# Reordering the set-up of the first graph layer, and moving the pairs' negated means to GpSimd

## What was changed

Statements change places on VectorE, ScalarE and TensorE, and the negated means of the pairs of tiles (spans 4 to 9) move from VectorE to GpSimd. On VectorE the first span's lo part now stands ahead of the third tile's negated mean and the fourth tile's statistics, the gate columns' lo part ahead of these statistics and of two lo parts, and the copy of a_sa's columns behind the statistics. On TensorE the turning of the score weights and the first product stand ahead of the third transposition, the product of the score weights ahead of the fourth, and three matmuls that keep the engine busy ahead of the turning of the vectors' rows. On ScalarE the gate columns are copied after the second tile is centred, and the first unit's hi part stands behind the fourth span's. The number of operations is the same.

```diff
--- before.py
+++ after.py
@@ -434,15 +434,33 @@
                 nc.gpsimd.tensor_tensor(w0_lo[:, :, c, cols], w0_raw[:, :, c, cols],
                                         w0_hi[:, :, c, cols].bitcast(f32), ALU.subtract).then_inc(ready, 1)
 
+            def pair_minus_mean(s):
+
+                j0, j1 = SPANS[s]
+                pool.wait_ge(mv_ready, j1)
+                nc.gpsimd.tensor_scalar(neg_mean[:, j0:j1], mean_var[:, j0:j1, 0], -1.0, None, ALU.mult
+                                        ).then_inc(neg_ready, 1)
+
             weights_lo(1, 1, slice(0, D), gcn_lo_ready)
             pair_rstd(0)
             pair_rstd(1)
+            pair_minus_mean(GT)
             weights_lo(3, 0, slice(0, DX), sa_lo_ready)
             load_adj_quarter(0, 0)
-            for r in range(2, PAIRED):
-                pair_rstd(r)
-                if r % 2 == 1:
-                    load_adj_quarter(0, r // 2)
+            pair_rstd(2)
+            pair_minus_mean(GT + 1)
+            pair_rstd(3)
+            load_adj_quarter(0, 1)
+            pair_minus_mean(GT + 2)
+            pair_rstd(4)
+            pair_minus_mean(GT + 3)
+            pair_minus_mean(GT + 4)
+            pair_rstd(5)
+            load_adj_quarter(0, 2)
+            pair_rstd(6)
+            pair_minus_mean(GT + 5)
+            pair_rstd(7)
+            load_adj_quarter(0, 3)
             pool.wait_ge(vec_loaded, 64)
             nc.gpsimd.tensor_scalar(bias_bc[:, :], bias_bc[:, :], 0.5, None, ALU.add).then_inc(xbias_ready, 1)
             pool.wait_ge(xbias_ready, 1)
@@ -528,22 +546,22 @@
             nc.scalar.copy(w0_hi[:, :, 1, 0:D], w0_raw[:, :, 1, 0:D]).then_inc(wsplit_hi, 1)
             relu_span(0)
             centre_span(1)
-            centre_span(2)
-            relu_span(1)
             act.wait_ge(cols_ready, 1)
             nc.scalar.copy(w0_hi[:, :, 1, D:DE], w0_raw[:, :, 1, D:DE]).then_inc(wsplit_hi, 1)
-            relu_span(2)
-            centre_span(3)
+            relu_span(1)
+            centre_span(2)
             act.wait_ge(w_turned_done, 1)
             nc.scalar.copy(w_turned[:, :, :, :], ps[:, 0, :].rearrange("p (e k c) -> p e k c", e=KD, k=KD)
                            ).then_inc(w_turned_ready, 1)
+            centre_span(3)
+            relu_span(2)
             act.wait_ge(w_sa_loaded, 16)
             nc.scalar.copy(w0_hi[:, :, 0, 0:DX], w0_raw[:, :, 0, 0:DX]).then_inc(wsplit_hi, 1)
-            unit_hi(0, 1)
-            relu_span(3)
             act.wait_ge(u_done, 1)
             nc.scalar.copy(w0_hi[:, :, 0, DX:DE], ps[:, 1, 0:2 * KD].rearrange("p (k s) -> p k s", k=KD)
                            ).then_inc(wsplit_hi, 1)
+            relu_span(3)
+            unit_hi(0, 1)
             centre_span(4)
             unit_hi(1, 1)
             unit_hi(2, 1)
@@ -832,53 +850,57 @@
             nc.vector.tensor_copy(w0_raw[:, :, 1, D:DE].rearrange("p k (s c) -> p c s k", s=2),
                                   ps[:, 5, 0:4 * KD].rearrange("p (c s k) -> p c s k", c=2, s=2)
                                   ).then_inc(cols_ready, 1)
-            nc.vector.tensor_copy(a_cols[:, :, :].rearrange("p k s -> p s k"),
-                                  ps[:, 5, 4 * KD:6 * KD].rearrange("p (s k) -> p s k", s=2)).then_inc(a_cols_ready, 1)
+            relu_span_lo(0)
             minus_mean(2)
-            tile_stats(3, 4)
-            relu_span_lo(0)
-            minus_mean(3)
-            relu_span_lo(1)
             dve.wait_ge(wsplit_hi, 2)
             nc.vector.tensor_tensor(w0_lo[:, :, 1, D:DE], w0_raw[:, :, 1, D:DE], w0_hi[:, :, 1, D:DE].bitcast(f32),
                                     ALU.subtract).then_inc(gate_lo_ready, 1)
+            tile_stats(3, 4)
+            nc.vector.tensor_copy(a_cols[:, :, :].rearrange("p k s -> p s k"),
+                                  ps[:, 5, 4 * KD:6 * KD].rearrange("p (s k) -> p s k", s=2)).then_inc(a_cols_ready, 1)
+            minus_mean(3)
+            relu_span_lo(1)
+            tile_stats(4, 6)
             relu_span_lo(2)
-            tile_stats(4, 6)
             tile_stats(6, 7)
-            minus_mean(4)
-            tile_stats(7, 8)
             relu_span_lo(3)
-            minus_mean(5)
             unit_lo(0, 1)
             dve.wait_ge(wsplit_hi, 4)
             nc.vector.tensor_tensor(w0_lo[:, :, 0, DX:DE], ps[:, 1, 0:2 * KD].rearrange("p (k s) -> p k s", k=KD),
                                     w0_hi[:, :, 0, DX:DE].bitcast(f32), ALU.subtract).then_inc(u_lo_ready, 1)
-            tile_stats(8, 9)
+            tile_stats(7, 8)
             unit_lo(1, 1)
             unit_lo(2, 1)
+            unit_lo(3, 1)
+            tile_stats(8, 9)
+            unit_lo(0, 0)
+            relu_span_lo(4)
+            unit_lo(1, 0)
             tile_stats(9, 10)
-            unit_lo(3, 1)
-            relu_span_lo(4)
-            unit_lo(0, 0)
-            unit_lo(1, 0)
-            minus_mean(6)
-            tile_stats(10, 11)
             unit_lo(2, 0)
             unit_lo(3, 0)
+            relu_span_lo(5)
+            tile_stats(10, 11)
+            tile_lo(4)
             tile_stats(11, 12)
-            for r in range(2, PAIRED):
-                if r + 3 < len(SPANS):
-                    relu_span_lo(r + 3)
-                tile_lo(2 * r)
-                if r + 5 < len(SPANS):
-                    minus_mean(r + 5)
-                if r == 5:
-                    score_columns(0, GT)
-                if r + 4 < PAIRED:
-                    tile_stats(2 * r + 8, 2 * r + 9)
-                tile_lo(2 * r + 1)
-                if r + 4 < PAIRED:
-                    tile_stats(2 * r + 9, 2 * r + 10)
+            tile_lo(5)
+            relu_span_lo(6)
+            tile_stats(12, 13)
+            tile_lo(6)
+            tile_stats(13, 14)
+            tile_lo(7)
+            tile_stats(14, 15)
+            relu_span_lo(7)
+            tile_lo(8)
+            tile_stats(15, 16)
+            tile_lo(9)
+            relu_span_lo(8)
+            score_columns(0, GT)
+            tile_lo(10)
+            tile_lo(11)
+            relu_span_lo(9)
+            for j in range(12, NT):
+                tile_lo(j)
             score_columns(GT, NT)
 
             def leaky_relu(b, p):
@@ -1317,15 +1339,15 @@
 
             keep_warm(7)
             transpose_span(0)
+            keep_warm(3)
             turn_rows()
-            keep_warm(3)
             transpose_span(1)
             keep_warm(1)
-            transpose_span(2)
             turn_score_weights()
             unit(0, 1)
+            transpose_span(2)
+            score_weights()
             transpose_span(3)
-            score_weights()
             unit(1, 1)
             unit(2, 1)
             unit(3, 1)
```

## The computation

```python
def _layernorm(x, axis=-1, eps=1e-05):
    m = jnp.mean(x, axis=axis, keepdims=True)
    v = jnp.var(x, axis=axis, keepdims=True)
    return (x - m) / jnp.sqrt(v + eps)

def _L0_gnn_ref(x, adj_a, adj_b, W_sa, a_sa, W_gcnb, b_gcnb, Wa, ba, Wb, bb):
    type_sum_a = adj_a @ x
    type_sum_b = adj_b @ x
    attn_a = jax.nn.sigmoid(jnp.concatenate([type_sum_a, x], axis=1) @ Wa.T + ba)
    attn_b = jax.nn.sigmoid(jnp.concatenate([type_sum_b, x], axis=1) @ Wb.T + bb)
    h = x @ W_sa
    Hd = h.shape[1]
    s_left = h @ a_sa[0, :Hd]
    s_right = h @ a_sa[0, Hd:]
    scores = s_left[:, None] + s_right[None, :]
    e = jnp.where(adj_a != 0, jnp.exp(-jax.nn.leaky_relu(scores, 0.01)), 0.0)
    attn = e / (jnp.sum(e, axis=1, keepdims=True) + 1e-05)
    x_a = attn @ h
    x_b = adj_b @ (x @ W_gcnb) + b_gcnb
    return jax.nn.sigmoid(attn_a * x_a + attn_b * x_b)

h = jnp.maximum(_layernorm(x, axis=-1), 0.0)
x = x + _L0_gnn_ref(h, adj, adj, ...)
h = jnp.maximum(_layernorm(x, axis=-1), 0.0)
x = x + _L1_gnn_ref(h, adj, ...)      # h1 = h @ edge_w, softmax(h1 @ h1.T under adj) @ (h @ weight), node weights, bias
```

## The kernel as it stood

| | |
|---|---|
| median of 3 runs | 381.08 us (380.06 to 381.47) |
| the profiled execution | 380.6 us, span 378.9 us |
| granted TensorE clock | 1.00 of full speed |
| TensorE busy | 372.3 us (98% of the span) |
| VectorE busy | 313.2 us (83%) |
| ScalarE busy | 264.3 us (70%) |
| GpSimd busy | 83.9 us (22%) |
| TensorE's share of the chain that ended last | 92% |

### Its profile

One profiled execution on the slowest core, in us unless ns is written; L12 is line 12 of the kernel. 1 busy time (PEld: TensorE's weight loads), 2 busy tenths in 40 slices (PEclk: granted clock), 3 DMA queues, 4 the chain that ended last, 5 costly groups with the idle time before them and its releaser, 6 DMA issues.

```text
span 378.9 us, 7615 instructions
## 1 busy us (share of the span) xinstructions
PE 372.3 (98%) x2885; PEld 357.3 (94%) x2885; DVE 313.2 (83%) x636; ACT 264.3 (70%) x416; POOL 83.9 (22%) x92
## 2 busy tenths in 40 slices
PE   7999999999999999999999999999999999999996
PEld 3999999999999999999988989999999999999996
DVE  5985899988998799879799779868999976766762
ACT  5875988886968697868266667656567766666771
POOL 4640000010001005000103700011211222345563
PEclk9999999999999999999999999999999999999999
DMA  7963255433344343000070056444345432312001
GB/s 237 286 181 104 80 143 166 143 111 112 112 112 111 111 111 112 0 0 2 0 248 18 2 152 203 146 147 123 108 138 150 151 93 78 80 51 55 16 17 42
DMA packets 21710, 40.26 MB, mean 106 GB/s; under 512 B 2072, under 2 KB 9008, under 8 KB 21680
## 3 DMA queue, kind: packets, MB, share of 16 engines
q1 hardware_dynamic: 12936, 22.82, 19.5%
q0 software_dynamic: 8448, 16.78, 15.3%
q10 hardware_dynamic: 296, 0.27, 0.2%
HBM read 37.76 MB, written 2.10 MB: 105 GB/s over the span
## 4 chain that ended last, share of the span: by engine, by line
PE 92%; DMA 3%; DVE 2%; issue 1%; ACT 1%; SPq 0%
PE ps L320 16%; PE ps L1368 8%; PE ps L1354 8%; PE ps L1353 8%; PE ps L1370 8%; PE ps L1369 8%; PE ps L1483 8%; PE ps L1485 8%; PE ps L1484 8%; PE ps L1467 3%; PE ps L1277 2%; PE ps L1288 2%; PE ps L1285 2%; DMA mask_t<-in_adj_t_dram 1%; DMA x_sb<-in_x_dram 1%
## 5 line engine op out<-in xcount | busy, mean ns | idle before, releaser
L1483 PE MATMUL ps<-s_hi,pt_hi 128*128 128x258 f32 x256 | 75.2, 294 | 0.1
L1368 PE MATMUL ps<-ab_hi,e_hi 128*128 128x258 f32 x256 | 72.4, 283 | 0.0
L1485 PE MATMUL ps<-s_hi,pt_lo 128*128 128x258 f32 x256 | 72.2, 282 | 0.0
L1369 PE MATMUL ps<-ab_lo,e_hi 128*128 128x256 f32 x256 | 72.1, 282 | 0.0
L1370 PE MATMUL ps<-ab_hi,e_lo 128*128 128x258 f32 x256 | 72.1, 281 | 0.0
L1484 PE MATMUL ps<-s_lo,pt_hi 128*128 128x256 f32 x256 | 71.9, 281 | 0.0
L469 POOL TENSOR_TENSOR pt_lo<-kept,pt_hi 128x512 fp32r<-128x512 f32 (+3 forms) x36 | 43.6, 1238 | 114.0 <-ACT pt_hi L708 114.0
L1353 PE MATMUL ps<-ab_hi,adj_ring 128*128 128x258 f32 x256 | 61.9, 282 | 0.0
L1354 PE MATMUL ps<-ab_lo,adj_ring 128*128 128x258 f32 x256 | 61.8, 282 | 0.0
L1484 PEld LDWEIGHTS ps<-s_lo,pt_hi 128*128 128x128 f32 x256 | 48.6, 190 | 0.0
L1370 PEld LDWEIGHTS ps<-ab_hi,e_lo 128*128 128x128 f32 x256 | 48.6, 190 | 0.0
(11 more groups left out here) (161 smaller groups left out, 821.6 us busy)
## 6 DMA issues: line engine op xcount, KB each, us to landing
adj_ring<-in_adj_t_dram POOLq DMA_DIRECT2D x16, 1024.0 KB, 5.6
mask<-in_adj_dram SPq DMA_DIRECT2D x10, 512.0 KB, 4.0
mask_t<-in_adj_t_dram SPq DMA_DIRECT2D x8, 512.0 KB, 3.8
out_dram<-o_sb SPq DMA_DIRECT2D x16, 128.0 KB, 1.7
x_sb<-in_x_dram SPq DMA_DIRECT2D x2, 512.0 KB, 6.6
mask_t<-in_adj_t_dram SPq DMA_DIRECT2D x2, 448.0 KB, 6.1
mask<-in_adj_dram SPq DMA_DIRECT2D x2, 448.0 KB, 6.0
sl_bc<-sl_dram SPq DMA_DIRECT2D x1, 768.0 KB, 4.1
```

What stands on the lines that cost most here:

```text
L1368: nc.tensor.matmul(ps[:, t, 0:DX], hi, ab_hi[:, j, 0, 0:DX], start=(j == 0), stop=False)
L1369: nc.tensor.matmul(ps[:, t, 0:D], hi, ab_lo[:, j, 0, 0:D], start=False, stop=False)
L1483: nc.tensor.matmul(o[:, 0:DX], pt_hi[:, j, :], s_hi[:, j, :], start=(j == 0), stop=False)
L1485: last = nc.tensor.matmul(o[:, 0:DX], pt_lo[:, j, :], s_hi[:, j, :], start=False, stop=(j == NT - 1))
```

## Measured

New time over old: 0.9978, so close to no change.

| | before | changed |
|---|---|---|
| median | 380.52 us (22 runs, 379.67 to 381.47) | 379.64 us (22 runs, 379.27 to 380.70) |
| ratio | | 0.9978 (95% interval 0.9972 to 0.9984) |
| the profiled execution, its span | 380.60 us, 378.9 us | 379.43 us, 377.7 us |
| VectorE busy | 313.2 us | 312.8 us |
| GpSimd busy | 83.9 us | 85.4 us |

The changed kernel is 0.22% faster, 0.88 us by the medians. The kernel before ran 22 times now; its first three runs had a median of 381.08 us, 0.56 us above that of all.

The account below looks back on a forecast made before the run. The prediction took TensorE as the bound after ten microseconds of waiting for data. Its terms, 0.25 less 0.24 plus about 0.2, gave a gain of some 0.2 us: 380.9 us, range 380.0 to 381.8.

Parts of the forecast that it names:

- What bounds the kernel: TensorE waits for data in the first ten microseconds, then is the bound; letting it begin earlier shifts all that follows.
- The wait in front of the turning: TensorE's 1.04 us gap before turning the score weights: load lands about 7.51, turning starts perhaps 7.65, 0.25 us earlier.
- The third transposition behind the first product: On TensorE, it no longer fills the gap before the turning and costs about 0.24 us of a busy engine.
- The wait of the fifth transposition: TensorE's 0.27 us gap before the fifth transposition: the relieved VectorE may close some, counted as about 0.2 us.
- The rival that the prediction feared: First unit's late hi part on ScalarE delays the fifth transposition half a microsecond or more: 382.0 us; no separate chance given.
- The step that failed: Three warming matmuls ahead of turning the vectors' rows on TensorE: the prediction gave this move no term.
- the three terms that the prediction had: TensorE's set-up: turning 0.25 us earlier, less 0.24 for the third transposition, plus about 0.2 before the fifth.

## Looking back

### Why the prediction was wrong

The prediction was 380.9 us, a gain of 0.2 us within the noise; measured was 379.64 us beside 380.52, a gain of 0.88 us with an interval of 0.6 to 1.1 (0.0016 to 0.0028 of 380.5).

**The cause of the measured gain.** TensorE, which from about 10 us on is busy without a gap and sets the end, begins that unbroken work earlier: its first product with the adjacency started at 35.41 and not 36.30 us. About half of the 0.88 us is shown to come from the early waits that the new lists and the moved negated means take away. The changed kernel with the vectors' rows turned ahead of the three warming matmuls again (matmuls that only keep TensorE busy) has all of the change but that reorder. Its trace had the data as late as the trace of the kernel before (fourth tile's statistics at 6.80 and 6.79 us, load of the score weights at 7.51 in both), and it reached the adjacency at 35.89, 0.41 us earlier; its median was 380.20 us beside 380.56 of the kernel before. The other half goes with that reorder by the times alone, whose intervals overlap, and why is open. That the two profiled executions differ by as much as the medians is partly chance, since in the changed kernel's the data landed 0.7 to 0.9 us earlier.

Each part undone alone took more than half of the gain away by the estimates: with the pairs' negated means back on VectorE the ratio to the kernel before was 0.9993, with the third transposition back ahead of the turning 0.9991, with the vectors' rows turned ahead of the warming matmuls again 0.9997, where the whole change has 0.9978. These intervals are wide (0.9980 to 1.0006, 0.9978 to 1.0003 and 0.9977 to 1.0018) and each overlaps that of the whole change, 0.9972 to 0.9984, in part. And single parts put into the kernel before gave nothing that the times resolve: the first lo part and the gate columns' lo part moved ahead alone 1.0012, the negated means moved alone 0.9996.

**What bounds the kernel: right.** It said that TensorE waits in the first ten microseconds and bounds the kernel from there, and that whatever lets it begin earlier shifts all that follows. In the changed kernel TensorE was busy 8.72 of the first 10 us and 5.00 of the next 5, where it had been 7.49 and 4.91, and the shift reached the end. Not all of the 8.72 is gain: the three warming matmuls took 1.49 and not 0.83 us of it, as this execution's clock rose later.

**The wait in front of the turning: right mechanism, too small, with a bound taken from one execution.** The prediction took the load's landing at 7.51 us as what the turning would wait for, and so a start at 7.65 and a gain of 0.25 us. In two traces with the new VectorE order that landing was 7.51 again and the turning began at 7.54 and 7.57, a gain of 0.32 to 0.35. In the changed kernel's own trace it began at 7.14, a gain of 0.75, because the data came early: the load landed at 6.81 and the fourth tile's rows at 5.9 and not 6.8 us, and what ended last was the first lo part, at 6.99. In all three traces with the old VectorE order the turning began 1.10 us after the start of the fourth tile's statistics (6.79 and 7.89, 6.47 and 7.57, 7.29 and 8.39), so with rows that land at 5.9 the old order too would have begun it near 7.0 (an estimate from that distance). The 0.75 of this pair is luck of the landing; the 7.51 was no floor, as the load landed anywhere from 6.81 to 7.91 us in eleven traces.

**The third transposition behind the first product: charged about right, against the wrong alternative.** The prediction charged 0.24 us. From the start of the turning to that of the second product, the kernel before took 10.11 - 7.89 = 2.22 us and the changed one 9.53 - 7.14 = 2.39, so 0.17; without the reorder of the warming matmuls it took 9.97 - 7.54 = 2.43, so 0.21. To put that transposition back in front is still worse by about 0.2 us: the adjacency then began at 35.88 with a landing of 7.31, where it began at 35.89 with a landing of 7.51 and the transposition behind the product. ScalarE's new order centres the third tile late. That part was not seen.

**The wait of the fifth transposition: right place, somewhat too small, its cause not seen.** The prediction saw its 0.27 us, said that a relieved VectorE might close some of it, and counted 0.2. It did not ask why VectorE was late. The pair's negated mean on VectorE took 1.20 us, held until GpSimd's subtraction of 128x516 ended, and the lo part of the score columns queued behind it. With the negated means alone moved to GpSimd, the way from the turning to the adjacency shrank from 28.41 to 28.11 us; with them put back into the changed kernel the adjacency began at 36.24 us, beside 35.89 in a trace with the same landing of the load. So the move is worth 0.30 to 0.35 us: besides the idle time it takes away the slow start behind it (the four transpositions 0.63 us, then 0.60) and the late centring of the pair. The rival that the prediction feared, a late hi part of the first unit that makes the fifth transposition wait, did not show: there was no idle time before it. The Trainium skill, in Advanced Engine Details and Errata, section VectorE Performance Modes (Mode Summary and Instruction Support), says that VectorE's second SBUF port is shared with GpSimd, so that GpSimd instructions and VectorE's two-port mode interfere with or block each other, and allows that mode to a tensor_scalar within SBUF whose dimension is even in source and destination. The traces agree: the four negated means of 128x2 that met the subtraction took 1.20, 0.95, 1.00 and 1.20 us and ended within 0.04 us of it, a negated mean of 128x1 during GpSimd's first subtraction took 0.15, and statistics took 0.39 during the second.

**The step that failed: the three warming matmuls ahead of the vectors' rows were put at nothing, without a reason.** At equal landings the three terms that the prediction had measured 0.35 less 0.21 plus 0.27, together 0.41 us, where it had 0.25 less 0.24 plus 0.2. That is twice the forecast and still half of the 0.88. The rest stands with the reorder, for which the sum had no term: without it the changed kernel's median was 380.20 us, with it 379.64, where the kernel before had 380.56 and 380.52 beside them. Without it 6 of 12 executions took more than 380.4 us, with it 2 of 22 (the kernel before: 16 of 29 and 14 of 22). The two were not timed side by side, and their intervals overlap.

How the reorder acts stays open. It did not make the first lo part earlier (6.99 us with it, 6.26 without) nor, in the traces at hand, the clock: the upper level was granted from 6.23 us on in the changed kernel, from 3.55 without the reorder and from 4.28 in the kernel before. What the long executions have in common is not shown for this kernel, as none of them was traced. Three traces of other orders stayed at TensorE's lower clock until about 9 us, where a turning took 1.06 and not 0.63 us, and they reached the adjacency late (36.64 to 37.08); in all three VectorE also waited 0.93 to 1.56 us for the gate columns' hi part, which may have a part in that. One of these three had the warming matmuls first, so the reorder doesn't rule a late rise out. Put into the kernel before alone, the reorder gave 0.9989 (0.9976 to 1.0001), which the times do not resolve.

**The time itself** missed its range, 380.0 to 381.8 us, by 0.36, also because 381.08 us, the median of three runs, was 0.56 us above the median of the 22 that include them. Either miss alone would have left it inside: 381.08 less 0.88 is 380.20, and 380.52 less 0.2 is 380.3.

### What to carry to other kernels

Follow an idle gap of the bounding engine back by two or three instructions on the engine that ended it, and compare each one's duration with its usual one: an instruction on two elements a partition that took 1.20 us stood in plain sight there, and moving it was worth more than the gap. In a set-up with several gates in series, what one of them wins can be lost at the next, so price the row as a whole, and ask of each reordered list what the next engine has in front of the step that was freed. A landing time from one trace is a sample, not a floor: take it from several, and compare two orders in traces with the same landings. Give every move of a diff a term in the sum, and a reason where that term is nothing.

### What the runs showed of the hardware that was not expected

The load of the score weights landed between 6.81 and 7.91 us in eleven traces with the same issues ahead of it (at 2.71 or 2.72 us), and the fourth tile's statistics, where they waited for its rows, began between 6.47 and 7.29. The load landed 0.7 to 1.0 us after the fourth tile's rows in ten of them and 1.8 us after in one.

TensorE's clock rose at different moments under an almost identical list. In the changed kernel's trace the three warming matmuls ran at the lower level (1.2 GHz) and all from 6.23 us on at the upper (2.4 GHz): the next warming matmul, at 6.66, took 0.38 us. In a trace of the kernel before with the same warming order, the negated means on GpSimd, and the lo parts and the turned weights ahead, the starts were the same to 0.02 us up to there, but the lower level lasted beyond 9 us: the next warming matmul, at 6.91, took 0.63 us. TensorE had been busy since 0.89 us in both, with no gap of more than 0.3 us up to 6.2 us. Over the eleven traces the upper level was first granted between 3.55 and 9.97 us.
